# Expert blocks of a two-layer model: gate product kept in PSUM, output projection with the weights stationary

## The diff under test

`expert_blocks` becomes two functions, `gated_blocks` (layer 0) and `wide_blocks` (layer 1). In both the tile `a` in SBUF is gone: the product of gate and up (layer 0) or the silu (layer 1) is written back into the PSUM bank that it was read from, and rounding and rest read it there; a bank is free for a later chunk when the rest has been taken (`a_done`), and no longer when the product or silu has been made (`a_ready`). Layer 0 has 2 pairs of banks for 4 chunks, layer 1 has 4 banks for 8 chunks.

The output projection has the weights as the stationary operand and the block's rows as the moving one: half as many matmuls, each 512 or 432 columns wide and not 256. Its result is feature by row, so VectorE copies it to SBUF (`yT`) and TensorE turns it back with 8 transposes, from which VectorE copies to `ysb`. The first chunk of the next block runs on TensorE ahead of those 8 transposes.

In layer 1, `add_results` (8 tiles, in each of the last three blocks) moves on VectorE from ahead of the copies to `ysb` to behind them. In layer 0 `table_chunk` moves likewise. ScalarE rounds the weights of the next set after chunks 1 and 2 and not 0 and 1. The semaphores of the attention are now cleared and freed at its end.

```diff
+def gated_blocks(nc, A, env):
...
+            def gate_and_up(n, s, f):
+                pe.wait_ge(a_done, n * FK + f + 1)
+                for m, to in enumerate((gp, upp)):
+                    for k in range(KD):
+                        c = (m * KD + k) * FF + f * P
+                        for q, (pw, ph) in enumerate(PASSES):
+                            mm = pe.matmul(to[f % 2][:, :], w_part[s][:, pw, c:c + P], hT[:, ph, k, :],
+                                           start=k == 0 and q == 0, stop=k == KD - 1 and q == 2)
+                mm.then_inc(gu_ready, 1)
...
+            def body(n, i, s):
+                w = w_part[s]
+                for f in range(1, FK):
+                    gate_and_up(n, s, f)
+                if not last(n):
+                    transposes(n + 1, i + s, 1 - s)
+                for j in range(KD):
+                    pe.wait_ge(yT_done, n * KD + j + 1)
+                    for k in range(FK):
+                        if j == 0:
+                            pe.wait_ge(a_done, n * FK + k + 1 + 2)
+                        c = WIN + k * D + j * P
+                        for q, (pw, pa) in enumerate(PASSES):
+                            mm = pe.matmul(yp[j][:, :], w[:, pw, c:c + P], aT[:, pa, k, :],
+                                           start=k == 0 and q == 0, stop=k == FK - 1 and q == 2)
+                    mm.then_inc(y_ready, 1)
+                if not last(n):
+                    opening(n + 1, 1 - s)
+                for j in range(KD):
+                    pe.wait_ge(yT_done, n * KD + j + 1 + KD)
+                for u in range(2):
+                    for t in (2 * u, 2 * u + 1):
+                        for j in range(KD):
+                            c = (t % 2) * D + j * P
+                            mm = pe.transpose(tp[u][:, c:c + P], yT[:, j, t * P:(t + 1) * P], ident[:, :])
+                    mm.then_inc(turned, 1)
...
+            def gate(n, f):
+                act.wait_ge(gu_ready, n * FK + f + 1)
+                act.activation(silu[:, f % 2], gp[f % 2][:, :], ACT.Silu).then_inc(silu_ready, 1)
+
+            def round_a(n, f):
+                act.wait_ge(a_ready, n * FK + f + 1)
+                act.activation(aT[:, 0, f, :], upp[f % 2][:, :], ACT.Copy).then_inc(a_hi, 1)
+            gate(0, 0)
+
+            def body(n, i, s):
+                v = next_set(n, 1)
+                for f in range(1, FK):
+                    gate(n, f)
+                    round_a(n, f - 1)
+                    if f < 3 and v is not None:
+                        round_weights(f - 1, v, 1 - s, i + s + 1)
+                round_a(n, FK - 1)
+                if not last(n):
+                    copy_hT(n + 1)
+                    gate(n + 1, 0)
...
+            def product(n, f):
+                dve.wait_ge(silu_ready, n * FK + f + 1)
+                dve.tensor_tensor(upp[f % 2][:, :], upp[f % 2][:, :], silu[:, f % 2], ALU.mult).then_inc(a_ready, 1)
+
+            def rest_of_a(n, f):
+                dve.wait_ge(a_hi, n * FK + f + 1)
+                dve.tensor_tensor(aT[:, 1, f, :], upp[f % 2][:, :], aT[:, 0, f, :].bitcast(F32), ALU.subtract
+                                  ).then_inc(a_done, 1)
+            product(0, 0)
+
+            def body(n, i, s):
+                for f in range(1, FK):
+                    product(n, f)
+                    rest_of_a(n, f - 1)
+                rest_of_a(n, FK - 1)
+                if not last(n):
+                    rest_of_hT(n + 1)
+                for j in range(KD):
+                    dve.wait_ge(y_ready, n * KD + j + 1)
+                    dve.tensor_copy(yT[:, j, :], yp[j][:, :]).then_inc(yT_done, 1)
+                if not last(n):
+                    product(n + 1, 0)
+                dve.wait_ge(y_stored[s], 16 * i + 16)
+                for u in range(2):
+                    dve.wait_ge(turned, 2 * n + u + 1)
+                    dve.tensor_copy(ysb[:, s, 2 * u:2 * u + 2, :], tp[u][:, :].rearrange("p (t d) -> p t d", d=D)
+                                    ).then_inc(ysb_done, 1)
+                if not (isinstance(n, int) and n >= CHUNKS - 1):
+                    table_chunk(dve, env, n * CHUNK, n * CHUNK_STEPS + POWER_STEPS + 1)
...
+def wide_blocks(nc, A, env):
...
+            def gate(n, s, f):
+                pe.wait_ge(a_done, n * FK + f + 1)
...
+            def silu(n, f):
+                act.wait_ge(g_ready, n * FK + f + 1)
+                act.activation(gp[f % NA][:, 0:BLK], gp[f % NA][:, 0:BLK], ACT.Silu).then_inc(a_ready, 1)
...
+                early = n - (NBLK - NB1) if isinstance(n, int) else -1
+                for f in range(FK):
                     dve.wait_ge(a_hi, n * FK + f + 1)
+                    dve.tensor_tensor(aT[:, 1, f, :], gp[f % NA][:, 0:BLK], aT[:, 0, f, :].bitcast(F32), ALU.subtract
                                       ).then_inc(a_done, 1)
+                    if early > 0 and f in (2, 5):
+                        add_results(dve, env, take(2), 0)
+                if not last(n):
                     rest_of_hT(n + 1)
...
+                if early >= 0:
+                    add_results(dve, env, take(8), 0)
```

More of the change, by code:

```diff
@@ L162, in experts_of @@
             own["w_part"] = [sb("w_part0_", [P, 2, width], F32R), own["w_part"][0]]
-        expert_blocks(nc, A, own, layer)
+        (wide_blocks if layer else gated_blocks)(nc, A, own)
         if layer == 0:
@@ L1811, in expert_blocks @@
         hT = sb("hT", [P, 2, KD, BLK], F32R)
-        silu = sb("silu", [P, 2, BLK]) if gated else None
-        a = sb("a", [P, NA, BLK])
+        silu = sb("silu", [P, 2, BLK])
         aT = sb("aT", [P, 2, FK, BLK], F32R)
+        yT = sb("yT", [P, KD, BLK])
+        ysb = sb("ysb", [P, 2, TPG, D])
+        tp = [bank(f"tp{i}") for i in range(KD)]
+        gp = [bank(f"gp{i}") for i in range(2)]
+        upp = [bank(f"up{i}") for i in range(2)]
+        yp = [bank(f"yp{i}") for i in range(KD)]
@@ new lines, in gated_blocks, with sweep, last @@
+        block = st.enter_context(nc.Block())
+        src, dst = env["slots0"].ap(), env["y0"].ap()
+        PIECES = (slice(0, WIN), slice(WIN, WIN + WOUT))
+        PASSES = ((0, 0), (0, 1), (1, 0))
+        def sweep(engine, body):
+            with engine.Fori(0, LOOPS) as i:
+                for s in range(2):
+                    body(i * 2 + s, i, s)
+            for s in range(NBLK - LOOPS * 2):
+                body(LOOPS * 2 + s, LOOPS + s // 2, s % 2)
+        def last(n):
+            return isinstance(n, int) and n == NBLK - 1
@@ new lines, in next_set, with _, load_weights, load_rows @@
+        def next_set(n, k):
+            return None if isinstance(n, int) and n + k >= NBLK else n + k
+        @block.sync
+        def _(sp):
+            def load_weights(v, buf):
+                load_set(sp, A, env, 0, v, buf, w_loaded[buf], lambda: sp.wait_ge(w_ready, v + 1))
+            def load_rows(n, s):
+                at = sp.value_load(env["first_slot"][0:1, bass.ds(n, 1)], min_val=0,
+                                   max_val=E * STRIDE0 + (SPARE0 - 1) * BLK0)
+                sp.wait_ge(rows_used, n + 1)
+                sp.dma_start(rows[:, s % 2], src[bass.ds(at, BLK), :].rearrange("(t p) d -> p t d", p=P)
+                             ).then_inc(rows_loaded[s % 2], 16)
+            sp.sem_inc(w_loaded[0], 16 * N_W)
+            load_rows(0, 0)
+            load_weights(1, 1)
+            def body(n, i, s):
+                if not last(n):
+                    load_rows(n + 1, s + 1)
+                v = next_set(n, 2)
+                if v is not None:
+                    load_weights(v, s)
+                sp.wait_ge(ysb_done, 2 * n + 2 + 2)
+                sp.dma_start(dst[bass.ds(n * BLK, BLK), :].rearrange("(t p) d -> p t d", p=P), ysb[:, s]
+                             ).then_inc(y_stored[s], 16)
+            sweep(sp, body)
+            sp.wait_ge(y_stored[0], 16 * (-(-NBLK // 2)) + 16)
+            sp.wait_ge(y_stored[1], 16 * (NBLK // 2) + 16)
@@ new lines, in _, with split @@
+        @block.gpsimd
+        def _(pool):
+            pool.sem_inc(w_ready, 2)
+            def split(v, par):
+                for q, c in enumerate(PIECES):
+                    pool.wait_ge(w_hi, 2 * v + q + 1)
+                    i = pool.tensor_tensor(w_part[par][:, 1, c], staging[par][:, c],
+                                           w_part[par][:, 0, c].bitcast(F32), ALU.subtract)
+                i.then_inc(w_ready, 1)
+            def body(n, i, s):
+                v = next_set(n, 1)
+                if v is not None:
+                    split(v, 1 - s)
+            sweep(pool, body)
@@ new lines, in _, with transposes, opening @@
+        @block.tensor
+        def _(pe):
+            pe.sem_inc(rows_used, 2)
+            def transposes(n, i, s):
+                if not (isinstance(n, int) and n == 0):
+                    pe.wait_ge(ysb_done, 2 * n)
+                pe.wait_ge(rows_loaded[s], 16 * (i + 1))
```

(194 more changed lines are left out.)

141 lines of the change are left out of this document (60 added, 81 removed).

## What the kernel has to compute

```python
# layer 0: gated experts, I = 512, plus a shared expert
g = silu(einsum('th,ehi->tei', xf, gate_w)); u = einsum('th,ehi->tei', xf, up_w)
combined = einsum('tei,eih,te->th', g * u, down_w, w)
# layer 1: plain experts, F = 1024, at most 1281 rows each
h = silu(einsum('ech,ehf->ecf', buf, w1))
out_buf = einsum('ecf,efh->ech', h, w2)
pair_out = out_buf[flat_e, slot] * keep[:, None]
combined = sum(pair_out.reshape(N, K, H) * k_probs[..., None], axis=1)
```

## Baseline

| | |
|---|---|
| measured, median of 3 | 2325.03 us |
| span of the profiled execution | 2328.1 us |
| PE, PEld, DVE, ACT, POOL busy | 72%, 56%, 58%, 38%, 27% of the span |
| PE output projection, both layers | 3408 matmuls, 454.2 us busy, 69.5 us idle before, 69.1 of it until the rest of a (DVE, L2037) |
| 870 to 1290 us (layer 0): transposes of rows on PE | 168 in 21.8 us |
| 870 to 1290 us: DVE rest of a, both operands in SBUF | mean 1782 ns |
| 1700 to 2270 us (layer 1): transposes of rows on PE | 184 in 20.8 us |
| 1700 to 2270 us: DVE multiply-and-scale of a fetched result (L2088), add to x (L2093) | mean 477 ns, 417 ns |
| 1000 to 1050 us, 1900 to 1950 us | granted TensorE clock 1.00 |
| 1700 to 1750 us, 2100 to 2150 us | granted TensorE clock 0.92, 0.93 |

### Profiler output for the unedited kernel

The page is one execution under the profiler, slowest core; times in us unless marked ns, Lnnn a source line. Parts: engine busy times, 40 slices in busy tenths (PEclk is TensorE's granted clock), DMA queues, the critical chain, the costliest instruction groups (busy, mean ns, idle before and its releaser), DMA issues. The chain is left out here.

```text
span 2328.1 us, 28615 instructions
## 1 busy us (share of the span) xinstructions
PE 1674.2 (72%) x9564; PEld 1305.8 (56%) x9564; DVE 1341.4 (58%) x2560; ACT 873.3 (38%) x1526; POOL 617.1 (27%) x406
## 2 busy tenths in 40 slices
PE   2979788985887468888899401244079899899990
PEld 0425242522777357777787301234079899899990
DVE  6374756566566646666666476998333344334464
ACT  0574747473443134344444102221034334334340
POOL 0001010101234533333333373414711011101155
PEclk7999999898899779999999755555589899999995
DMA  6600000000001343333443131011222212222135
GB/s 221 225 1 1 1 0 0 0 1 27 1 35 38 138 151 124 117 121 134 135 135 109 57 94 67 0 37 54 91 67 83 68 31 82 68 76 74 32 109 154
DMA packets 116385, 172.22 MB, mean 74 GB/s; under 512 B 9913, under 2 KB 84025, under 8 KB 116033
## 3 DMA queue, kind: packets, MB, share of 16 engines
q1 hardware_dynamic: 104000, 137.37, 17.8%
q0 software_dynamic: 12288, 33.57, 4.6%
HBM read 108.73 MB, written 62.18 MB: 73 GB/s over the span
## 5 line engine op out<-in xcount | busy, mean ns | idle before, releaser
L1955 PE MATMUL ex_dd<-w_part,ex_aT 128*108 128x256 f32 (+1 forms) x3408 | 454.2, 291 | 69.5 <-DVE ex_aT L2037 69.1
L1955 PEld LDWEIGHTS ex_dd<-w_part,ex_aT 128*108 128x108 f32 (+1 forms) x3408 | 426.0, 184 | 89.2 <-DVE ex_aT L2037 87.5
L1895 POOL TENSOR_TENSOR w_part<-staging,w_part 128x2048 fp32r<-128x2048 f32 (+1 forms) x58 | 229.3, 3973 | 724.8 <-ACT w_part L1975 724.8
L2037 DVE TENSOR_TENSOR ex_aT<-ex_a,ex_aT 128x432 fp32r<-128x432 f32 (+1 forms) x284 | 328.4, 1169 | 153.9 <-ACT ex_aT L1984 151.1
L1942 PE MATMUL ex_gp<-ex_hT,w_part 128*128 128x432 f32 (+1 forms) x1704 | 378.5, 374 | 17.6 <-issue 13.7
L1942 PEld LDWEIGHTS ex_gp<-ex_hT,w_part 128*128 128x128 f32 x1704 | 324.0, 192 | 48.1 <-issue 18.4
L1993 ACT ACTIVATE ex_a<-ex_gp 128x432 f32<-128x432 f32 x192 | 102.1, 532 | 332.8 <-PE ex_gp L1942 299.7
L2062 DVE COPY ex_ysb<-ex_dd 108x512 f32<-108x512 f32 (+1 forms) x94 | 65.0, 691 | 222.9 <-PE ex_dd L1955 219.9
L1984 ACT ACTIVATE ex_aT<-ex_a 128x432 fp32r<-128x432 f32 (+1 forms) x284 | 162.2, 580 | 43.5 <-DVE ex_a L2044 43.5
L1282 POOL DMA_INDIRECT slots<-dn_hall,put x128 | 134.6, 1052 | 134.9 <-DVEq L1591 97.8
L486 POOL TENSOR_TENSOR at_oT<-at_sums,at_den 128x512 f32<-128x512 f32 x16 | 20.3, 1270 | 457.8 <-DVE at_den L838 430.8
(11 more groups left out here) (277 smaller groups left out, 2627.6 us busy)
## 6 DMA issues: line engine op xcount, KB each, us to landing
slots<-zero SPq DMA_DIRECT2D x70, 256.0 KB, 3.1
staging<-L_ffn_w SPq DMA_DIRECT2D x16, 1024.0 KB, 9.1
staging<-L_ffn_gate_w SPq DMA_DIRECT2D x23, 512.0 KB, 4.8
staging<-L_ffn_up_w SPq DMA_DIRECT2D x23, 512.0 KB, 5.9
staging<-L_ffn_down_w SPq DMA_DIRECT2D x23, 512.0 KB, 7.0
ex_rows<-slots SPq DMA_DIRECT2D x23, 512.0 KB, 3.9
y<-ex_ysb SPq DMA_DIRECT2D x23, 512.0 KB, 3.0
ex_rows<-slots SPq DMA_DIRECT2D x24, 432.0 KB
```

The lines of the kernel that those rows point to most:

```text
L1895: i = pool.tensor_tensor(w_part[par][:, 1, c], staging[par % AHEAD][:, c], w_part[par][:, 0, c].bitcast(F32), ALU.subtract)
L1955: mm = pe.matmul(dd[u][0:R, t * D:(t + 1) * D], aT[:, pa, k, c:c + R], w_out(par, pw, k), start=k == 0 and q == 0, stop=k == FK - 1 and q ...
L2037: dve.tensor_tensor(aT[:, 1, f, :], a[:, f % NA], aT[:, 0, f, :].bitcast(F32), ALU.subtract).then_inc(a_done, 1)
```

## Expected

Both expert stages were taken as bound by TensorE. Before 2325, layer 0 +60, layer 1 -26, additions with the longer tail +19: about 2376 us, between 2340 and 2408 us; faster 0.08, within 0.3% 0.05, slower 0.87.

## Timing with the edit

Slower: a run takes 2.8% more time than it did.

The changed kernel took 2387.13 us (median of 4 runs, 2383.45 to 2398.55) against 2324.53 us before; ratio 1.0282, interval 1.0252 to 1.0312. The forecast was 2376 us. The total hides two large moves of opposite sign: in the profiled executions the expert blocks of layer 0 went from 474 to 577 us, those of layer 1 from 578 to 535 us.

A forecast was written before the change was run, and what follows sets the result against it.

The forecast's parts named there:

- The bank wait: Layer 0, inside the chunks: chunks 2 and 3 each start about 2.2 us late, waiting for a PSUM pair; 4.4 us a block.
- The clock: Layer 0, TensorE: one block built up at full clock gives +2.4 us; no slowing of the clock was included.
- Layer 0 as a whole: Expert blocks of layer 0: net +3.0 us a block, or +2.4 built up; +55 to +69 us over 23 blocks.
- the old wait: Layer 0, ahead of the output projection: TensorE's 2.1 us a block of waiting for the rest of a goes.
- the transposes back: Layer 0, after the output projection: eight transposes cost 1.0 us a block.
- the output projection gave back: Layer 0, output projection: the halved count of matmuls gives back about 0.3 us a block.
- Layer 1 as a whole: Expert blocks of layer 1: -1.1 us a block, -26 us over 24 blocks, and about +19 us for additions and tail.
- The 96 narrow matmuls: Layer 1, output projection: they took 11.57 us a block; 48 of the new shape should take 9.56, plus transposes 0.9.
- new weights: Layer 1, chunks: rounding them holds two chunks up for about 3 us a set, as much as the old wait there.
- The additions: Layer 1, eight behind the copies: hold the next block's rests up some 5 us twice, delay the end by 7; about +19 us.

## Looking back

### Why the prediction was right, and which terms were off

**The main cause.** In layer 0 a pair of PSUM banks is now given back by the rest of its chunk, and each engine did the next chunk's work first: silu of f before rounding f-1, product of f before the rest of f-1. So with two pairs of banks TensorE had to stand still after a chunk until that chunk's silu and product and then the rest of the chunk before had followed, 2.01 us, twice in each of 23 blocks: 92.8 us of waits. Turning the two orders round and nothing else took the kernel from 2387.1 to 2271.4 us, and leaving the order and moving only the phase table and weight rounding left it at 2388.4 us. With the orders turned and the two moved as well, it took 2243.3 us, 81 us less than the 2324.5 of before: the waits fell to 0.6 us. The product in PSUM itself cost next to nothing (700 against 692 ns).

**The bank wait: right.** The prediction said 2.2 us twice a block, 4.4 us; the block read in the trace has 2.01 and 2.01, and the stage 92.8 us where 101 was said. It came from the order of the instructions in the diff and the durations of silu, rounding and rest on the page before, which sum to 2.1 with the 0.2 us ahead of them. One link was another: the prediction counted the rounding (0.62) and squeezed the product in beside it, and in the trace the product (0.70) ends 0.25 us after the rounding and is what the rest follows.

**The clock: missed.** The prediction took TensorE at full clock throughout layer 0, as before (0.99 over the stage). The waits brought the granted clock to 0.91: six matmuls took 2.4 us in place of 1.5 behind the second wait, with the clock at 1.2 GHz from 1120.4 to 1123.4 us. Gate and up were busy 337.6 us against 288.1 us in the kernel with the order turned round and the two moves, so 49.5 us more, about half of the 92.8 us of waits on top of them. The Trainium skill, page "TensorE: Matmul & The Clock Gate", section "What's actually happening", says that the array's clock is passed at half rate after idleness and at full rate after sustained activity. The trace agrees in the two levels and in the drop behind idle time.

**Layer 0 as a whole: too small.** Predicted +55 to +69 us, with +60 in the sum; measured 474 to 577 us, +103. This splits into three parts. TensorE's idle time went from 47.8 to 95.5 us, +47.7, where 4.4 - 2.1 us a block, +53, was said: the old wait that goes was right too (48 us said, 46.6 measured). The half clock added +52.3 us (busy 481.5 us, against 429.2 in the kernel with the order turned round and the moves), where nothing was said. What is left is +3.0 us (429.2 against 426.2 busy before), where 1.0 - 0.3 us a block, +16, was said: the transposes back took 1.0 us as said, but the output projection gave back some 0.9 us a block and not 0.3, from 6.60 us busy in a block of before to 5.69 in one of after.

**Layer 1 as a whole: too small a gain.** Predicted -26 + 19 = -7 us; the stage went from 578 to 535 us, and layer 1 of the change alone took 2286.2 us, 38 us less than before. TensorE was busy 35.0 us less in the stage and idle 8.0 us less. Three terms were off. The 96 narrow matmuls were priced at the 11.57 us of a block at full clock, but their mean over the stage is 294.9 / 24 = 12.3 us, against 230.8 / 24 = 9.6 us of the wide ones: 64 us less and not 48, of which the chunks ahead of them took 13 back (236.4 to 249.5 us). Most of the gain in a block need not be the halved count: 96 x 256 = 24576 columns became 48 x 432 = 20736, since the rows no longer stand in the array 108 at a time, and at an equal time per column that alone takes 11.57 to 9.8 us by estimate, where 9.6 was measured. Idle time of TensorE with no releaser in the profile, where its loop starts over, fell from 13.7 to 1.8 us; it was in the trace before and I kept it. And new weights held the chunks up for 0.83 + 1.21 = 2.0 us a set, where 3 was said.

**The additions: near.** Behind the copies they held the next block's rests up: TensorE waited 6.46 and 4.72 us ahead of chunk 4 of the last two blocks, where about 5 twice was said. The time from the end of the layer 1 stage to the end of the kernel grew by 2.6 us only (52.1 to 54.7), where 7 and more was said. Put back ahead of the copies they gave some 15 us (2371.7 us), of a term of 19.

**So** the forecast of 2376 us against 2387 is closer than its parts, and that is luck: 41 us too little loss in layer 0 (101 against 60, by the kernel with layer 1 alone changed) and 31 us too little gain in layer 1 (38 against 7) nearly cancel. The sum as written gives 2325 + 60 - 26 + 19 = 2378 us, not 2376. The direction rested on the bank wait, and that was shown.

### What to carry to other kernels

When a result is kept in PSUM longer, ask which instruction now frees the bank and what stands ahead of it in its engine's order; put the freeing chain (round and rest of f-1) ahead of the next chunk's work. Waits in a dense TensorE stage can cost half as much again through the clock, as here (92.8 us of waits, 49.5 us more in the matmuls), or nothing, as in the kernel of before (46.6 us of waits in layer 0 at a clock of 0.99), so read the granted clock beside the idle time. And check each layer of a change by itself: here one part gained 38 us while the other lost 101, and with the order turned round the other gained too.

### What the hardware showed that I had not expected

- Two waits of 2.01 us in a block of 25 us were enough for the granted clock to fall to 1.2 GHz for most of chunk 3 in the block shown (mean 0.62 over its 4.46 us), and to 0.91 over the stage. Smaller waits did not do it in two other kernels: three waits of 1.12, 0.78 and 0.17 us in a block of the kernel before left the clock at 1.00 from 1030 to 1151 us, and so did one wait of 1.05 to 1.45 us a block in the kernel with the order turned and the table left in place, whose clock was 1.00 in all seven stretches of 50 us that I read between 870 and 1220 us. In between it went either way: with the product put back in SBUF, waits of 1.21 and 1.81 us came before a clock of 0.71 in one block, and waits of 1.08 and 1.81 us before a clock of 1.00 in the block ahead of it.
- A VectorE subtraction of 128x512 with both operands in SBUF took 0.68 us with GpSimd idle and 4.09 us beside a GpSimd subtraction; with one operand in PSUM it took 0.68 us beside one.
- VectorE writing its product back over its own input in PSUM took 700 ns, against 692 ns to SBUF; ScalarE's silu in place in PSUM took 519 ns against 532 to SBUF.
- With half the matmuls in the loop of layer 1's output projection, TensorE's idle time without a releaser at the loop's start fell from 13.7 to 1.8 us, and the instruction queues moved 36 and 35 packets in place of 60 and 37. That the loop's size is the reason was not tried.
